# A new order of every engine's instruction list in a pipelined hybrid vision block

## The diff under test

The entries of the lists of TensorE, ScalarE, VectorE and GpSimd stand in a new order in the fill, the turn and the drain; no entry is added to the work or taken from it. The wait that stood alone ahead of the drain's first `keep_busy(2)` becomes an entry of its own with it (`first_busy(2)`). Nearly 1,130 lines of the lists are new and as many gone. Entries of the turn that are guarded by `LEFT`, `first` or `late` run only for the pairs those names hold. Of the nine products of a layer, the order now is another one too, within what the two signals (behind product 3 and product 8) allow. The core of the diff:

```diff
@@ TensorE
+            def first_busy(n):
+                pe.wait_ge(emb_out, PAIRS * EMBS)
+                keep_busy(n)
...
             def turn(it, par, on):
...
                 if on[2]:
                     layer_W2(it - 2)
-                if on[6]:
-                    rounded_hidden_transposes(it - 6, 2)
                 if on[4]:
                     transposes(it - 4, 1)
+                if on[6]:
+                    rounded_hidden_transposes(it - 6, 2)
                 if on[1]:
                     embed_chunk(it - 1, EMB_BB, range(4, 6))
...
-                if on[6]:
-                    ffn_out(it - 6, 2)
                 if on[4]:
                     transposes(it - 4, 2)
+                if on[6]:
+                    ffn_out(it - 6, 2)
                 if on[3]:
                     layer_F2(it - 3)
...
             def drain():
...
                 rounded_token_transposes(14, 0)
-                keep_busy(1)
                 ffn_in(14, 0)
                 scores(15)
                 rounded_hidden_transposes(*last_tile(13))
+                keep_busy(9)
+                ffn_out(*last_tile(13))
                 keep_busy(2)
-                ffn_out(*last_tile(13))
+                rounded_token_transposes(14, 1)
+                ffn_in(14, 1)
+                rounded_hidden_transposes(14, 0)
+                mixed_values(15, 0)
+                ffn_out(14, 0)
...
@@ ScalarE, turn
                 if on[4]:
                     token_norm(it - 4)
+                if on[2]:
+                    products(it - 2, L_, range(4, 5))
+                if on[6]:
+                    gate_tanh(it - 6, 1, par)
+                if on[2]:
+                    products(it - 2, L_, range(6, 7))
                 if on[6]:
                     round_tokens(it - 6, par, 2)
                 if on[2]:
+                    embed_out(it - 2, EMB_LA)
...
@@ ScalarE, fill
             def fill():
                 embed_out(0, EMB_BB)
+                embed_out(0, EMB_GA)
                 products(0, G_, range(0, 1))
+                products(0, G_, range(5, 6))
                 products(0, G_, range(1, 2))
...
-                embed_out(0, EMB_GA)
+                embed_out(0, EMB_LA)
                 products(0, L_, range(0, 1))
...
@@ VectorE, turn
                 if on[2]:
                     taps(it - 2, L_, 1)
+                    taps(it - 2, L_, 2)
...
                 if on[6]:
                     finished(it - 6, 2)
                 if on[2]:
-                    taps(it - 2, L_, 2)
                     taps(it - 2, L_, 3)
-                if on[6]:
-                    hidden_round(0, it - 6, 3, par)
+                if on[3]:
+                    add_loc(it - 3)
                 if on[2]:
                     taps(it - 2, L_, 4)
...
@@ GpSimd, turn
                     sum_products(it - 3, F2_, 3)
+                if on[6]:
+                    hidden_scale(it - 6, 3)
+                if on[3]:
+                    sum_products(it - 3, F2_, 4)
                 if on[5]:
                     if not late(it - 5):
                         output_center(it - 5)
...
```

More of the change, by code:

```diff
@@ L1122, in drain @@
[L1122 to L1130, removed]
+                keep_busy(3)
+                keep_busy(3)
+                mixed_values(14, 0)
+                rounded_hidden_transposes(*last_tile(12))
@@ new lines, in drain @@
+                mixed_values(14, 1)
+                ffn_out(*last_tile(12))
+                rounded_token_transposes(13, 1)
+                mixed_values(14, 2)
+                ffn_in(13, 1)
+                rounded_hidden_transposes(13, 0)
+                transposes(15, 0)
+                ffn_out(13, 0)
+                transposes(15, 1)
+                transposes(15, 2)
+                keep_busy(3)
+                keep_busy(1)
+                rounded_token_transposes(13, 2)
+                mlp_wide(15, 'qw1', U_Q1, xT)
@@ L1131, in drain @@
+                mlp_half(15, 'vw1', U_V1, xT)
+                rounded_token_transposes(13, 4)
+                mlp_wide(15, 'kw2', U_K2, hk)
+                ffn_in(13, 4)
+                mlp_half(15, 'kw2', U_K2, hk)
+                rounded_hidden_transposes(13, 3)
+                ffn_out(13, 3)
+                values(15, False)
+                rounded_token_transposes(14, 0)
+                keep_busy(2)
                 values(15, True)
-                rounded_token_transposes(14, 0)
@@ L1423, in turn @@
                     token_norm(it - 4)
-                if on[6]:
-                    round_tokens(it - 6, par, 2)
                 if on[2]:
-                    products(it - 2, L_, range(3, 4))
                     products(it - 2, L_, range(4, 5))
@@ L1448, in turn @@
+                if on[6]:
+                    if it - 6 in LEFT:
+                        rounded_tokens(it - 6, 5)
+                if on[3]:
+                    products(it - 3, F2_, range(7, 8))
+                if on[6]:
+                    rounded_tokens(it - 6, 2)
+                if on[3]:
+                    products(it - 3, F2_, range(5, 6))
+                    products(it - 3, F2_, range(6, 7))
                 if on[5]:
                     mixed_values_out(it - 5, 0)
-                if on[3]:
-                    products(it - 3, F2_, range(2, 3))
@@ L1461, in turn @@
                 if on[3]:
-                    products(it - 3, F2_, range(6, 7))
+                    products(it - 3, F2_, range(3, 4))
                 if on[5]:
                     mixed_values_out(it - 5, 1)
-                if on[2]:
-                    if first(it - 2):
-                        weight_sums()
                 if on[6]:
@@ L1598, in turn @@
                         rounded_hidden(it - 6, 4)
-                if on[2]:
-                    products(it - 2, F1_, range(3, 4))
+                if on[1]:
+                    products(it - 1, G_, range(3, 4))
+                    products(it - 1, G_, range(8, 9))
+                if on[4]:
+                    mlp_out(it - 4, U_V1, hv, 'vb1', ACT.Gelu, 1)
+                if on[2]:
+                    products(it - 2, F1_, range(0, 1))
+                    if first(it - 2):
+                        weight_sums()
+                if on[4]:
+                    mlp_out(it - 4, U_V1, hv, 'vb1', ACT.Gelu, 2)
+                if on[1]:
+                    embed_out(it - 1, EMB_GA)
+                if on[2]:
+                    products(it - 2, F1_, range(5, 6))
+                    products(it - 2, F1_, range(6, 7))
+                if on[6]:
+                    if it - 6 in LEFT:
+                        round_tokens(it - 6, par, 5)
+                if on[2]:
+                    products(it - 2, F1_, range(2, 3))
+                    products(it - 2, F1_, range(3, 4))
+                if on[4]:
+                    keys_out(it - 4, 0)
+                if on[1]:
+                    products(it - 1, L_, range(0, 1))
+                if on[4]:
+                    keys_out(it - 4, 1)
+                if on[5]:
+                    round_tokens(it - 5, odd, 0)
+                if on[1]:
+                    products(it - 1, L_, range(2, 3))
+                if on[2]:
                     products(it - 2, F1_, range(4, 5))
                 if on[6]:
-                    if it - 6 in LEFT:
-                        mean_square(it - 6, 5, par)
+                    round_hidden(it - 6, 4)
                 if on[5]:
@@ L1609, in turn @@
                 if on[1]:
-                    products(it - 1, L_, range(0, 1))
+                    products(it - 1, L_, range(1, 2))
+                if on[2]:
+                    products(it - 2, F1_, range(1, 2))
                 if on[5]:
@@ L1668, in fill @@
-                products(1, G_, range(8, 9))
+                mix_out(0)
                 loc_out(0)
                 products(0, F1_, range(0, 1))
+                products(0, F1_, range(5, 6))
+                products(0, F1_, range(7, 8))
+                products(1, G_, range(7, 8))
                 products(0, F1_, range(1, 2))
-                embed_out(1, EMB_GA)
+                products(1, G_, range(6, 7))
+                products(0, F1_, range(4, 5))
+                products(1, G_, range(1, 2))
@@ L1673, in fill @@
+                products(1, G_, range(3, 4))
+                products(0, F1_, range(6, 7))
+                products(1, G_, range(2, 3))
+                products(1, G_, range(5, 6))
                 products(0, F1_, range(2, 3))
                 products(0, F1_, range(3, 4))
-                products(0, F1_, range(4, 5))
+                products(1, G_, range(4, 5))
+                products(1, G_, range(8, 9))
+                products(0, F1_, range(8, 9))
+                embed_out(1, EMB_GA)
@@ L1686, in fill @@
-                products(1, L_, range(6, 7))
-                products(1, L_, range(7, 8))
-                embed_out(1, EMB_LA)
+                products(1, L_, range(7, 8))
+                f1_out(0)
```

(130 more changed lines are left out.)

1724 lines of the change are left out of this document (789 added, 935 removed).

## The program it belongs to

```python
loc = dwconv(gelu(conv(x, pl_w, pl_b, stride=PATCH)), pl_dw, pl_pw, pl_pwb)
g = gelu(conv(wavelet_packet(x), pg_w1, pg_b1))
g = gelu(dwconv(g, pg_dw, pg_pw, pg_pwb))
h = (1.0 - gate) * loc + gate * conv(g, pg_w2, pg_b2)
h = relu(dwconv(h, f1_dw, f1_pw, f1_pwb))
h = relu(dwconv(h, f2_dw, f2_pw, f2_pwb))
h = dwconv(loc + h, f3_dw, f3_pw, f3_pwb)          # then layernorm, cls token
h = concat([tokens(h), txt])                       # 1 + 196 + 128 tokens of 192
h = h + attention(layernorm(h))                    # q, k, v: two-layer MLPs, gelu
h = h + ffn(layernorm(h))                          # up, gate = split(bitlinear(h)); bitlinear(silu(gate) * up)
```

## Where the time went without the edit

| | |
|---|---|
| time, median of 3 runs | 1128.59 us (1127.58 to 1128.95) |
| profiled execution: its own time, span | 1129.06 us, 1127.3 us |
| TensorE busy (matmuls) | 1034.4 us, 92% |
| VectorE busy | 978.2 us, 87% |
| ScalarE busy | 879.5 us, 78% |
| GpSimd busy | 789.7 us, 70% |
| TensorE clock granted, mean | 0.979 of full |
| instructions | 19101 |

### Its profile

The page is one execution under the profiler, slowest core; times in us unless marked ns, Lnnn a source line. Parts: engine busy times, 40 slices in busy tenths (PEclk is TensorE's granted clock), DMA queues, the critical chain, the costliest instruction groups (busy, mean ns, idle before and its releaser), DMA issues.

```text
span 1127.3 us, 19101 instructions
## 1 busy us (share of the span) xinstructions
PE 1034.4 (92%) x5643; PEld 702.2 (62%) x5694; DVE 978.2 (87%) x2859; ACT 879.5 (78%) x2167; POOL 789.7 (70%) x919
## 2 busy tenths in 40 slices
PE   5886999999999999999999999999999999887965
PEld 4664776666757576766667575767676676453622
DVE  0679767999989898999999898989999999788686
ACT  3546758797989888897979798888979886866545
POOL 4346375878788787878787887878787887665334
PEclk9988899999999999999999999999999999999979
DMA  8111000101001010101010010101010000000000
GB/s 347 51 44 43 1 27 27 50 5 48 24 19 53 10 62 10 61 10 58 5 65 6 20 51 10 62 10 61 10 62 1 24 9 17 12 21 13 16 13 23
DMA packets 23686, 41.14 MB, mean 36 GB/s; under 512 B 3648, under 2 KB 20384, under 8 KB 21280
## 3 DMA queue, kind: packets, MB, share of 16 engines
q1 hardware_dynamic: 23584, 39.93, 10.4%
HBM read 31.02 MB, written 7.99 MB: 35 GB/s over the span
## 4 chain that ended last, share of the span: by engine, by line
DVE 37%; PE 23%; ACT 21%; issue 8%; POOL 8%; DMA 2%; SPq 0%; DVEq 0%; POOLq 0%; ACTq 0%
DVE bank L2278 8%; PE bank L575 6%; ACT xh L1312 3%; PE bank L607 3%; ACT y_sb L1321 3%; ACT early L1298 3%; DVE y_f L2561 2%; DVE ya L2541 2%; DVE st_a L2336 2%; DVE bank L2268 2%; PE bank L609 2%; PE bank L618 2%; PE bank L617 2%; ACT prod L1298 2%; ACT sq_f L1375 2%
## 5 line engine op out<-in xcount | busy, mean ns | idle before, releaser
L2278 DVE SCALAR_TENSOR_TENSOR bank<-padA,c_col,bank 128x406 f32<-128x406 f32 x560 | 358.4, 640 | 8.8
L575 PE MATMUL bank<-x_sb,w_emb 128*128 128x392 f32 x576 | 218.6, 508 | 4.6 <-ACT padB L1239 1.8
L1298 ACT ACTIVATE prod<-padB,c_col 128x196 f32<-128x196 f32 x432 | 176.1, 452 | 20.2 <-DVE padB L2290 15.0
L575 PEld LDWEIGHTS bank<-x_sb,w_emb 128*128 128x128 f32 x576 | 100.9, 192 | 61.5 <-issue 10.1
L1298 ACT ACTIVATE early<-padB,c_col 128x196 f32<-128x196 f32 x288 | 118.4, 448 | 5.2 <-POOL accB L3578 5.1
L3544 POOL TENSOR_TENSOR yg<-y_f,c_gout 128x512 f32<-128x512 f32 (+2 forms) x73 | 92.8, 1272 | 38.8 <-DVE y_f L2561 38.8
L553 PE MATMUL bank<-accA,w_sq 128*128 128x196 f32 x256 | 67.7, 346 | 14.3 <-POOL accB L3578 11.2
L3560 POOL TENSOR_TENSOR prod<-prod 128x392 f32<-128x392 f32 x48 | 49.0, 1022 | 41.3 <-ACT prod L1298 41.3
L2541 DVE SCALAR_TENSOR_TENSOR ya<-th,bank 128x512 f32<-128x512 f32 (+2 forms) x73 | 49.7, 680 | 25.7 <-ACT th L1370 25.6
L724 PE MATMUL bank<-w_in,xq 128*128 128x512 bf16 (+2 forms) x252 | 66.5, 380 | 5.7 <-ACT xq L1364 3.1
L3563 POOL TENSOR_TENSOR prod<-prod 128x392 f32<-128x392 f32 x48 | 48.8, 1016 | 32.3 <-ACT prod L1298 32.3
(11 more groups left out here) (320 smaller groups left out, 2985.3 us busy)
## 6 DMA issues: line engine op xcount, KB each, us to landing
x_sb<-xt SPq DMA_DIRECT2D x16, 1176.0 KB, 5.3
out<-o_sb SPq DMA_DIRECT2D x64, 96.0 KB, 1.9
w_sq<-squares SPq DMA_DIRECT2D x1, 3840.0 KB, 15.8
h_sb<-txt SPq DMA_DIRECT2D x32, 51.8 KB
out<-o_sb SPq DMA_DIRECT2D x32, 48.0 KB, 2.0
h_sb<-txt SPq DMA_DIRECT2D x32, 44.2 KB
w_in<-win SPq DMA_DIRECT2D x1, 1024.0 KB, 17.8
h<-h SPq DMA_DIRECT2D x16, 48.0 KB, 1.9
```

Source lines behind the costliest of these rows:

```text
L575: done = mm(pE[:, 0:2 * N_PATCH], w_emb[:, k, m, :], x_sb[:, k, :], start=k == 0, stop=k == KC - 1)
L1298: made = go(grid(prod[ACC[s] ^ 1][:, k, :]), tap_view(padB[min(s, 2)], SIDE, k), ACT.Copy, scale=tapcol(s, 1, k))
L2278: v.scalar_tensor_tensor(grid(acc if k == TAPS - 1 else run), tap_view(pad, ROWS_A, k), tapcol(s, 0, k), grid(run), ALU.mult, ALU.add).the ...
```

## On the chip

Change in run time: +1.2%.

The kernel takes 1140.49 us (median; 1140.35 to 1142.16) against 1128.09 us (1126.48 to 1128.95): a ratio of 1.0115, with a 95% interval of 1.0097 to 1.0133. It is slower by 12.4 us. The profiled execution took 1142.16 us with a span of 1140.4 us, against 1127.3 us before, so the traces differ by 13.1 us.

The account below looks back on a forecast made before the run. The prediction took TensorE and VectorE, both nearly full in the steady turn, as the bound, with only waits able to move. It summed 1128.6 - 3 - 3 - 6 = 1116.6 us, predicting 1117 us, range 1101 to 1138 us.

Parts of the forecast that it names:

- The drain: From 1000 us on, TensorE idles 33.6 us; starting tiles of pairs 13 to 15 earlier should win some 6 us.
- The busy times: Whole kernel: no operation goes away, so each engine's busy time stays and only waits can move.
- The steady turns: Repeating 61.8 us turns: a fifth of TensorE's 1.45 us idle time won, 0.3 us a turn, 3 us in all.
- VectorE's wait for the tanh: VectorE's longest wait in the turn, for ScalarE: 14.2 us over eight turns, 1.8 us a turn; new lists move the tanh.
- The fill: First turns: evacuating the embedding earlier and mixing pair 0's and pair 1's products shortens dependence chains, winning 3 us.
- The way named in which it could end slower: Reordered ScalarE or VectorE list lengthens an in-order wait 1 us in each of eleven turns: 1139 us, nothing won elsewhere.

## Afterwards

### Why the prediction was wrong

It forecast 1117 us: 3 us won in the steady turns, 3 in the fill, 6 in the drain. Measured were 1140.49 us.

**Main cause.** The new order of the working entries in the drain makes the last of the 16 pairs late. Its way from the start of its embedding to the end grew from 276.1 to 294.5 us; with only the drain lists of the kernel before put back it was 279.6 us, and the kernel took 1128.93 us, 11.6 us less than the changed one. The drain's filler matmuls (`keep_busy`, whose results nobody reads) are not the cause: with them left out of both kernels the new order was still 10.1 us slower (1145.93 against 1135.80 us), and with them alone put back in their old places the changed kernel took 1143.40 us. The new order in the earlier part of the drain alone gave 1133.76 us, in the later part alone 1138.65 us; the two losses, 4.8 and 9.7 us over the 1128.93, do not simply add up.

**What the 18.4 us are made of.** Some 3.5 us remain with the old drain behind the new turn (279.6 instead of 276.1 us); the other 14.9 go with the drain's lists. By stretches, 10.4 us are lost until the last of VectorE's nine taps of pair 15's layer F1, 6.7 from there to the last tap of F3, 4.9 are won back in the next stretch, where fewer entries are left, and 6.2 are lost behind the pair's last `late_output_stats`. VectorE, through which both the last pair's layers and its feed-forward pass, does nearly the same instructions on the way (753 and 752). It takes 9.70 us more of busy time for them and idles 8.70 us more. Two things are read from the traces:

1. Some VectorE instructions got slower. Three lines that read two tensors from SBUF take 7.6 of the 9.70 us; two taps more that fall into the window are another 1.3. Groups of VectorE from pair 15's embedding to the end, before and after (busy us, mean ns | idle before):

```profile
L2409 DVE SCALAR_TENSOR_TENSOR w_g<-h,mv_f,c_row 128x192 f32<-128x192 f32 x15 | 5.6, 436 | 0.0
L2471 DVE SCALAR_TENSOR_TENSOR y_sb<-y_sb,nm_y,c_row 128x192 f32<-128x192 f32 (+1 forms) x12 | 4.4, 410 | 0.0
L2510 DVE SCALAR_TENSOR_TENSOR w_g<-h,mv_f,c_row 128x192 f32<-128x192 f32 x10 | 4.3, 460 | 0.1
```

```profile
L2414 DVE SCALAR_TENSOR_TENSOR w_g<-h,mv_f,c_row 128x192 f32<-128x192 f32 x15 | 9.6, 686 | 0.0
L2476 DVE SCALAR_TENSOR_TENSOR y_sb<-y_sb,nm_y,c_row 128x192 f32<-128x192 f32 (+1 forms) x12 | 6.5, 584 | 0.2 <-POOL rs_y L3550 0.2
L2515 DVE SCALAR_TENSOR_TENSOR w_g<-h,mv_f,c_row 128x192 f32<-128x192 f32 x10 | 5.8, 608 | 0.0
```

   The slow ones start while GpSimd runs a wide `tensor_tensor`, and end some 0.2 us after it; alone they take 0.41 us. The new lists let the two meet more often: in the whole kernel 43 of the 80 `w_g` operations of 128x192 start beside a GpSimd operation of 196 columns or more, where 6 did before. Here five of them beside GpSimd, in the timeline of the kernel after (start, us, engine, line; runs on one line merged):

```profile
872.71 1.03 POOL L3579 TENSOR_TENSOR prod<-prod 128x392 f32<-128x392 f32 x1
872.81 2.92 DVE L2414 SCALAR_TENSOR_TENSOR w_g<-h,mv_f,c_row 128x192 f32<-128x192 f32 x3
...
874.38 1.13 POOL L3576 TENSOR_TENSOR early<-early 128x392 f32<-128x392 f32 x1
...
875.47 1.39 POOL L3557 TENSOR_TENSOR yg<-y_f,c_gout 128x512 f32<-128x512 f32 x1
...
876.20 1.55 DVE L2414 SCALAR_TENSOR_TENSOR w_g<-h,mv_f,c_row 128x192 f32<-128x192 f32 x2
```

2. VectorE waits longer for what other entries hand it. From pair 15's embedding on, it waits 11.2 us instead of 4.2 for TensorE's `ffn_out` (read by `finished`), and 5.2 instead of 1.6 for TensorE's attention scores (read by `key_offsets`), 10.6 us more in these two, with others shorter. Only the wait for the scores goes with the order: without the filler matmuls it is 2.4 us in the old order and 7.1 in the new, while the wait for `ffn_out` is 11.3 us in the old and 9.8 in the new, so that one can grow without the new order. The new list has entries of pair 12 ahead of the last pair's taps: `gated(12, 1)`, `lifted(12, 1)` and `finished(12, 0)` ahead of the last tap of F2, `finished(12, 1)` ahead of taps 5 to 8 of F3 (in the old list ahead of tap 8 alone). From the last tap of F1 to that of F3 it takes 44.7 us instead of 38.0. When ScalarE's work was rearranged so that this `finished` came 2.7 us later, the last tap of F3 came 2.6 us later, and the kernel took 1146.73 us instead of 1140.49. Waits of VectorE from pair 15's embedding to the end, before and after:

```profile
DVE o_sb L2551 <- PE bank L744: 4.2, 4, 1.6
...
DVE r_key L2594 <- PE bank L670: 1.6, 1, 1.6
```

```profile
DVE o_sb L2556 <- PE bank L744: 11.2, 11, 1.8
...
DVE r_key L2599 <- PE bank L670: 5.2, 3, 2.2
```

How the time divides between the two, and which entries matter most, stays open: no run undid VectorE's lists alone or kept the slow instructions apart from GpSimd. The slow instructions need not cost time everywhere: with the old drain behind the new turn VectorE was 9.7 us longer busy ahead of pair 15's embedding than in the kernel before (757.1 and 747.3 us), and the kernel took 1128.93 us. That the order delays the last pair's layers is the steadier finding: from F1's last tap to F3's three kernels with the old order there took 38.0 us and a fourth, without the fillers, 40.7; the seven with the new order took 44.3 to 48.7.

**The steps of the prediction.**

- The drain, "some 6 us" won of TensorE's 33.6 us of idle time: this is the step that failed. It took idle time of TensorE for time that a new order can win, and named no chain of work that this idle time held up. What the runs showed in its place: the end follows the last pair's chain, and the new drain lists lost 11.6 us instead of winning 6 (1140.49 against 1128.93 us with only these lists put back). When the last pair was 4.9 us late at F1's last tap and the old order stood behind it, the kernel ended 4.7 us late. Which of the moved entries hold that chain up is argued above from the traces, and not shown by a run.
- The busy times were taken to stay, so that only waits can move: wrong. VectorE's busy time rose from 978.2 to 997.6 us with no instruction added. By the start of pair 15's embedding, 2108 instructions had taken 757.0 us instead of 747.3.
- The steady turns, 3 us won: measured 61.90 instead of 61.82 us a turn, about 1 us lost in eleven turns. VectorE's wait for the tanh (14.2 us in eight turns) did go, but the weighting `w_g` took 23.1 us instead of 14.5 between 400 and 900 us, and waits for GpSimd's product and TensorE's scores (11.1 us) came in the tanh's place.
- The fill, 3 us won: right in kind, and larger, 5.3 us at the start of pair 15's embedding. It lies ahead of the steady turns: pair 6 began 6.0 us earlier (288.9 instead of 294.9). It is not safe: with the old drain behind it, 3.7 us were lost again before the last pair's F1 was done, where the new turn meets the old drain, and that kernel was no faster than before. In two profiled executions with the same fill and turn, of the kernels with part of the fillers left out and with the fillers in their old places, pair 15 began at 851.4 and 848.8 us, so the gain is not there in every execution.
- The way named in which it could end slower, an in-order wait of 1 us more in every turn, gave about the measured time, 1139 us, but the time is right by luck: the turn grew by only 0.08 us. The stated range, to 1138 us, did not reach that 1139 us.

**The clock.** TensorE's mean granted clock on the last pair's way also fell, from 0.96 to 0.91 of full, and in the stretch behind the last `late_output_stats` from 0.83 to 0.72. It is not the main cause: the kernel before without its fillers had 0.88 on that way, less than the changed kernel with them, and was still 4.7 us faster (1135.80 against 1140.49 us). It may carry a part. Taking the fillers out lowered the clock on the way by 0.08 in the old order and by 0.05 in the new (0.96 to 0.88, 0.91 to 0.86) and lengthened the way by 7.4 and 2.4 us; by these rates the fall of 0.05 is worth some 2 to 5 of the 18.4 us. This is an estimate; no run held the clock fixed.

### What to carry to other kernels

In the drain of a pipeline, follow the last item's chain through the engines and count, on the engine that carries it, what stands ahead of each of its steps: idle time elsewhere is no reserve unless that chain waits for it. A reordering can also change busy times: before calling them fixed, see which VectorE instructions read two tensors from SBUF, and which wide GpSimd operations the new order puts beside them. A piece on the chain that ended last is worth its length only if nothing else was as late: with 11.7 us of filler matmuls taken off the chain the kernel took 1141.97 us instead of 1140.49. A wait that grew is not yet the mark of a change: see whether it also grows where the change is absent.

### What the runs showed of the hardware

- A VectorE `scalar_tensor_tensor` with two tensors in SBUF (128x192) took 0.41 us alone and up to 1.17 us beside GpSimd's sums of products (392 columns), 1.45 us beside its multiplication by a row (512 columns). VectorE's taps, which read one tensor from SBUF and one from PSUM, took 640 ns before pair 15's embedding in the old order and 641 in the new: they did not get slower. Beside GpSimd's operations on 1 to 6 columns the `scalar_tensor_tensor` stayed at 0.41 us, although some of those last 0.6 to 1.3 us. The page "SBUF — State Buffer" of the Trainium skill, section "Who interferes with whom", says that a VectorE instruction with two SBUF inputs contends with a GpSimd instruction that reads SBUF; the trace agrees for the wide ones (0.41 to 1.45 us).
- The filler matmuls are worth something: without them the kernel before took 1135.80 us instead of 1128.05, with the mean granted clock at 0.957 instead of 0.979, and the changed kernel 1145.93 instead of 1140.49.
- The last pair's 36 embedding matmuls (128x392, f32) took 492 ns at the median in both kernels; what differed was when they ran, from 851.2 to 894.6 us with the old order and from 845.9 to 907.0 with the new.
